# Attention scores on four 32-row strips, masks added by VectorE with the maximum, and a final sum of weighted rows

**Profile.** The page is one execution under the profiler, slowest core; times in us unless marked ns, Lnnn a source line. Parts: engine busy times, 40 slices in busy tenths (PEclk is TensorE's granted clock), DMA queues, the critical chain, the costliest instruction groups (busy, mean ns, idle before and its releaser), DMA issues.

```text
span 2505.3 us, 60929 instructions
## 1 busy us (share of the span) xinstructions
PE 2264.7 (90%) x17693; PEld 1865.3 (74%) x17693; DVE 1401.9 (56%) x3872; ACT 1237.1 (49%) x4595; POOL 1446.7 (58%) x2104
## 2 busy tenths in 40 slices
PE   4889999999999999999993488777799999999998
PEld 3777767777777777777782366666699999999966
DVE  6767256666666666666417522222455555555557
ACT  2555245656666666666420254444355555555500
POOL 6877356666666666666620377777555555555500
PEclk7999889999999999999965699999899999999955
DMA  7989640000000000000100011111122222222265
GB/s 161 185 175 175 289 151 0 0 0 0 0 0 0 0 0 0 0 0 0 33 1 0 21 53 51 53 53 51 55 66 68 67 67 67 67 67 67 63 202 174
DMA packets 150361, 155.40 MB, mean 62 GB/s; under 512 B 26529, under 2 KB 126685, under 8 KB 147997
## 3 DMA queue, kind: packets, MB, share of 16 engines
q1 hardware_dynamic: 131254, 116.26, 18.1%
q0 software_dynamic: 19072, 38.72, 4.9%
HBM read 91.47 MB, written 63.43 MB: 62 GB/s over the span
## 4 chain that ended last, share of the span: by engine, by line
PE 73%; POOL 10%; issue 8%; DVE 6%; DMA 2%; ACT 1%; DVEq 0%; SPq 0%; POOLq 0%; ACTq 0%
PE bank L1495 12%; PE bank L1514 11%; POOL slot_rows L1442 8%; PE bank L778 6%; PE bank L860 5%; PE bank L811 5%; PE bank L573 5%; PE bank L875 4%; PE bank L798 3%; PE bank L804 3%; PE bank L920 2%; PE bank L867 2%; PE bank L783 2%; PE bank L1610 2%; PE bank L1608 2%
## 5 line engine op out<-in xcount | busy, mean ns | idle before, releaser
L1571 POOL DMA_INDIRECT routed_rows<-xT x300 | 332.2, 1107 | 268.6 <-DVE xT L1558 180.7
L1524 ACT ACTIVATE xT<-bank,xT 128x128 f32<-128x128 f32 x1200 | 342.4, 369 | 267.8 <-PE bank L1495 267.8
L1034 ACT ACTIVATE work<-bank,work 128x128 f32<-128x128 f32 x1024 | 360.0, 387 | 88.5 <-DVE work L1083 88.5
L956 POOL TENSOR_SCALAR work<-work 128x128 f32<-128x128 f32 x768 | 271.2, 372 | 226.0 <-DVE work L1088 222.5
L1442 POOL DMA_INDIRECT slot_rows<-work x288 | 276.4, 960 | 203.3 <-DVE work L1427 124.8
L1535 DVE COPY xT<-region 128x1028 f32 x302 | 211.3, 700 | 247.1 <-issue 150.0
L1495 PE MATMUL bank<-xT 128*128 128x128 f32 x2408 | 336.4, 283 | 0.0
L1514 PE MATMUL bank<-xT 128*128 128x128 f32 x2400 | 317.7, 275 | 0.0
L1495 PEld LDWEIGHTS bank<-xT 128*128 128x128 f32 x2408 | 293.4, 192 | 15.7 <-DVE xT L1541 2.1
L1514 PEld LDWEIGHTS bank<-xT 128*128 128x128 f32 x2400 | 292.9, 192 | 0.0
L1096 DVE COPY region<-bank 128x512 f32<-128x512 f32 x256 | 177.1, 692 | 145.3 <-PE bank L860 145.3
(11 more groups left out here) (246 smaller groups left out, 4406.5 us busy)
## 6 DMA issues: line engine op xcount, KB each, us to landing
region<-in_x_dram SPq DMA_DIRECT2D x192, 196.0 KB
slot_rows<-region SPq DMA_DIRECT2D x16, 1225.5 KB, 20.9
xT<-slot_rows SPq DMA_DIRECT2D x302, 64.5 KB, 1.8
xT<-routed_rows SPq DMA_DIRECT2D x17, 1024.0 KB, 5.6
region<-in_L_ffn_re_w_dram SPq DMA_DIRECT2D x32, 256.0 KB, 5.5
routed_rows<-xT POOLq DMA_INDIRECT x300, 2.3
slot_rows<-work POOLq DMA_INDIRECT x288, 2.3
out_dram<-xT SPq DMA_DIRECT2D x17, 256.0 KB, 2.5
```

Source lines behind the costliest of these rows:

```text
L956: nc.gpsimd.tensor_scalar(p, p, rinv[:, n:n + 1], 0.0, ALU.mult, ALU.add).then_inc(norm_done, 1)
L1034: nc.scalar.activation(probs[r][:, j * MAIN:(j + 1) * MAIN], bank[r][:, j * MAIN:(j + 1) * MAIN], ACT.Exp, bias=nmax[:, n:n + 1], accum_ou ...
L1524: nc.scalar.activation(act_r[u % 2][:, k, :], bank[2 + u % 2][:, k * 128:(k + 1) * 128], ACT.Gelu, bias=tile_w[u % 3][:, 2 * HIDDEN + k:2 ...
L1571: nc.gpsimd.indirect_dma_start(routed_rows, bass.IndirectOffsetOnAxis(ap=y_to[u], axis=0), y_row[u], None).then_inc(y_sent[u], 16)
```

**Starting point.**

| | before |
|---|---|
| median of 3 runs | 2510.45 us (2506.39 to 2513.03) |
| the profiled execution: time, span | 2507.1 us, 2505.3 us |
| TensorE, VectorE, ScalarE, GpSimd busy | 90%, 56%, 49%, 58% |
| 600 to 900 us (attention): TensorE, VectorE, ScalarE, GpSimd busy | 297.71, 198.50, 184.73, 200.30 us |
| granted TensorE clock, 600 to 900 us | 1.00 |
| granted TensorE clock, 2400 to 2450 us (final sum) | 0.50 |
| data moved, 2400 to 2450 us | 203 GB/s |

**Computes.**

```python
Q = jnp.einsum('bhsi,hid->bhsd', xh, Wq)        # K, V alike; 16 heads, hd = 32
scores = jnp.einsum('bhsd,bhtd->bhst', Q, K)
scores = jnp.where(causal[None, None], -jnp.inf, scores)
A = jax.nn.softmax(scores, axis=-1)
F = jnp.einsum('bhst,bhtd->bhsd', A, V)
...
for e in range(E):                               # 16 experts, the 4 best per token
    routed = routed + combine[:, e:e + 1] * _mlp(x, re_w1[e], re_b1[e], re_w2[e], re_b2[e])
return routed + shared                           # shared: mean of two experts
```

**Patch.**

- Head sets are numbered anew, so that each set takes one strip of 32 rows of every group of four heads; a set's scores are four matmuls of 32 rows by 128 columns. The masks leave TensorE, and GpSimd's zeroed keys go. The tail scores become eight matmuls per bank, of 64 rows and 32 query columns, instead of four.
- VectorE adds the mask, negates, and takes the minimum, head by head, in one operation that writes to SBUF. ScalarE's exponentials read from there with scale -1.
- The turned sets 2 and 3 are copied by ScalarE: set 2 ahead of the tail exponentials, set 3 behind them.
- A token's weight travels with its dispatched row (130 values a row instead of 129), and the routed experts' output is multiplied by it where it was copied.
- In the last stage the four gathered rows are added over a whole group at once, two by GpSimd; the bias matmul has 128 rows, zeros beyond 18.

```diff
         def s_fill(pe, u):
             for g in range(QUADS):
-                for k in range(2):
-                    rows = slice(64 * k, 64 * k + 64)
-                    last = nc.tensor.matmul(bank[2 * (g // 2) + k][:, (g % 2) * 2 * MAIN:(g % 2 + 1) * 2 * MAIN],
-                                            qk[u][rows, g, 0:MAIN], k_own[rows, g, :, :], start=False, stop=(g % 2 == 1))
...
+                for r in range(SETS):
+                    rows = slice(HD * r, HD * r + HD)
+                    last = nc.tensor.matmul(bank[r][:, g * MAIN:(g + 1) * MAIN], qk[u][rows, g, 0:MAIN],
+                                            qk[u][rows, QUADS + g, 0:MAIN], start=(g == 0),
+                                            stop=(g == QUADS - 1))
+                    if g == QUADS - 1:
+                        last.then_inc(s_mm[r], 1)
...
                 for k in range(2):
-                    for a in range(2):
-                        last = nc.tensor.matmul(bank[6 + p][64 * a:64 * a + 64, k * SEQ:(k + 1) * SEQ],
...
+                    for g in range(QUADS):
+                        last = nc.tensor.matmul(bank[6 + p][BLOCK * g:BLOCK * g + BLOCK, k * SEQ:(k + 1) * SEQ],
+                                                q_tail[rows, g, 2 * p + k, :], qk[u][rows, QUADS + g, :],
...
                     st_fill(pe, w)
                     f_fill(1)
                     t_fill(2)
-                    mask_fill(pe, 0)
-                    mask_fill(pe, 1)
                     t_fill(3)
                     f_fill(2)
-                    mask_fill(pe, 2)
                     f_fill(3)
-                    mask_fill(pe, 3)
-                    pe.wait_ge(ko_ready, at(i, u, 2, 2 + 2))
-                    settle(pe)
                     s_fill(pe, w)
...
                     def exps(r):
-                        act.wait_ge(max_done, at(i, u, SETS, r + 1))
                         for j in range(OWN):
                             n = OWN * r + j
-                            nc.scalar.activation(probs[r][:, j * MAIN:(j + 1) * MAIN], bank[r][:, j * MAIN:(j + 1) * MAIN],
-                                                 ACT.Exp, bias=nmax[:, n:n + 1], accum_out=rsum[:, n:n + 1]).then_inc(exp_done, 1)
+                            p = probs[r][:, j * MAIN:(j + 1) * MAIN]
+                            act.wait_ge(max_done, at(i, u, HEADS, n + 1))
+                            nc.scalar.activation(p, p, ACT.Exp, bias=nmax[:, n:n + 1], scale=-1.0,
+                                                 accum_out=rsum[:, n:n + 1]).then_inc(exp_done, 1)
+                    def turn_copy(r):
+                        act.wait_ge(t_mm, at(i, u, SETS, r + 1))
+                        nc.scalar.copy(probsT[:, r, :, 0:MAIN], bank[r][:, :].rearrange("p (j s) -> p j s", j=OWN)).then_inc(ta_ev, 1)
...
                     v_tail_evac()
+                    turn_copy(2)
                     for p in range(2):
                         act.wait_ge(maxt_done, at(i, u, 2, 2 + p + 1))
                         tail_exps(p)
+                    turn_copy(3)
...
                 def maxes(r):
                     dve.wait_ge(s_mm[r], at(i, u, 1, 1))
-                    nc.vector.tensor_reduce(nmax[:, OWN * r:OWN * r + OWN], bank[r][:, :].rearrange("p (j s) -> p j s", j=OWN),
-                                            AX.X, ALU.max, negate=True).then_inc(max_done, 1)
+                    if not first:
+                        dve.wait_ge(t_mm, at(i, u, SETS, r + 1 - SETS))
+                    settle(dve)
+                    for j in range(OWN):
+                        n = OWN * r + j
+                        nc.vector.tensor_tensor_reduce(probs[r][:, j * MAIN:(j + 1) * MAIN], bank[r][:, j * MAIN:(j + 1) * MAIN],
+                                                       mask_main[:, 0, :], -1.0, 3.0e38, ALU.add, ALU.min,
+                                                       accum_out=nmax[:, n:n + 1]).then_inc(max_done, 1)
...
-                t_evac(2)
-                t_evac(3)
...
-            def output_of(r):
-                nc.vector.tensor_copy(y_row[r], bank[4 + r % 2][:, 0:D]).then_inc(r_ev, 1)
+            def output_of(r, copied):
+                dve.wait_ge(to_ready, copied)
+                nc.vector.tensor_scalar(y_row[r], bank[4 + r % 2][:, 0:D], y_end[r][:, 1:2], None, ALU.mult).then_inc(r_ev, 1)
...
-        combT = [carve_x(CT * 128, ALL_EXPERTS) for _ in range(2)]
+        combT = [carve_x(CT * 128) for _ in range(2)]
...
+                nc.vector.tensor_tensor(z[:, 0:n, 0, :], z[:, 0:n, 0, :], z[:, 0:n, 1, :], ALU.add).then_inc(y_step, 1)
...
+                nc.vector.tensor_tensor(o, z[:, 0:n, 0, :], bank[j % 2][:, 0:n * 128].rearrange("p (t d) -> p t d", t=n),
+                                        ALU.add).then_inc(y_step, 1)
...
+                nc.vector.tensor_tensor(o, o, z[:, 0:n, 2, :], ALU.add).then_inc(y_add, 1)
...
+        def final_pool(pool):
+            for j in range(CGROUPS):
...
+                nc.gpsimd.tensor_tensor(z[:, 0:n, 2, :], z[:, 0:n, 2, :], z[:, 0:n, 3, :], ALU.add).then_inc(z_pair, 1)
```

More of the change, by code:

```diff
@@ L48 @@
 ASSIGNED = PADDED * TOPK
-ROW = D + 1
+ROW = D + 2
 MASKED = -1e30
@@ L88, in build @@
         b1T = sb("b1T", [128, ALL_EXPERTS * FB])
-        b2_rows = sb("b2_rows", [ALL_EXPERTS, D])
+        b2_rows = sb("b2_rows", [128, D])
         work = sb("work", [128, 9600])
@@ L147, in fold_loads @@
                 sp.dma_start(wqkv_sb[:, :, c, :], w.rearrange("h i d -> i h d")).then_inc(attnw_in, 16)
-            wo_sets = wo_sb.rearrange("p (c e a n) -> p c a e n", c=2, a=2, e=2)
-            wo_quads = Wo.rearrange("p (c a e n) -> p c a e n", c=2, a=2, e=2)
-            for c in range(2):
-                for a in range(2):
-                    sp.dma_start(wo_sets[:, c, a, :, :], wo_quads[:, c, a, :, :]).then_inc(attnw_in, 16)
+            wo_sets = wo_sb.rearrange("p (r j d) -> p r j d", r=SETS, j=OWN)
+            wo_quads = Wo.rearrange("p (j r d) -> p r j d", r=SETS, j=OWN)
+            for r in range(SETS):
+                sp.dma_start(wo_sets[:, r, :, :], wo_quads[:, r, :, :]).then_inc(attnw_in, 16)
             sp.dma_start(bl_raw, bl).then_inc(attnw_in, 16)
@@ L158, in fold_loads @@
                          se_b1.rearrange("e (f p) -> (e f) p", p=128)).then_inc(ffnb_in, 16)
+            sp.wait_ge(b2_zero, 1)
             sp.dma_start(b2_rows[0:EXPERTS, :], re_b2).then_inc(ffnb_in, 16)
@@ L180, in setup_pool @@
             pool.wait_ge(zero_rows, 3)
+            nc.gpsimd.memset(b2_rows[:, :], 0.0).then_inc(b2_zero, 1)
         POOL_CONST = 6
+        b2_zero = sem("b2_zero")
         W_BANKS = -(-PATCH_STEPS // 4)
@@ L223, in fold_pe @@
                     if c == 2:
-                        g, q = 2 * (g // 2) + q // 2, 2 * (g % 2) + q % 2
+                        g, q = q, g
                     last = nc.tensor.matmul(bank[5][32 * q:32 * q + 32, c * QUADS + g:c * QUADS + g + 1],
@@ L729, in build @@
         q_tail = carve(HEADS * BLOCK).rearrange("p (g h s) -> p g h s", g=QUADS, h=QH)
-        parity = carve(2)
         assert wk[0] <= 9600, wk[0]
-        QZ_AT = W_ELEMS - HEADS * SEQ - 2 * QUADS * MAIN
-        k_own = region[:, QZ_AT:QZ_AT + 2 * QUADS * MAIN].rearrange("p (g e s) -> p g e s", g=QUADS, e=2)
+        QZ_AT = W_ELEMS - HEADS * SEQ
         probsT = region[:, W_ELEMS - HEADS * SEQ:].rearrange("p (r j s) -> p r j s", r=SETS, j=OWN)
-        wv_own = qkv_w[:, 2, :, :].rearrange("p (c a e b) d -> p a b c e d", c=2, a=2, e=2)
         mask_main = sb("mask_main", [128, OWN, MAIN], BF16)
@@ L742, in build @@
         qk_mm, qk_ev, v_mm, v_ev = sem("qk_mm"), sem("qk_ev"), sem("v_mm"), sem("v_ev")
-        xs_ready, qt_ready, ko_ready, vo_ready = sem("xs_ready"), sem("qt_ready"), sem("ko_ready"), sem("vo_ready")
+        xs_ready, qt_ready, vo_ready = sem("xs_ready"), sem("qt_ready"), sem("vo_ready")
         s_mm = [sem(f"s_mm{r}") for r in range(SETS)]
-        max_done, exp_done, t_mm, t_ev, f_mm, norm_done = (sem(n) for n in (
-            "max_done", "exp_done", "t_mm", "t_ev", "f_mm", "norm_done"))
+        max_done, exp_done, t_mm, t_ev, ta_ev, f_mm, norm_done = (sem(n) for n in (
+            "max_done", "exp_done", "t_mm", "t_ev", "ta_ev", "f_mm", "norm_done"))
         st_mm, maxt_done, expt_done, normt_done, tt_mm, tt_ev, tb_ev = (sem(n) for n in (
@@ L756, in head_of @@
         def head_of(r, j):
-            return QH * (2 * (r // 2) + j // 2) + 2 * (r % 2) + j % 2
+            return SETS * j + r
         def attn_masks_pool(pool):
@@ L788, in v_tail_fill @@
                 last = nc.tensor.matmul(bank[6][j * BLOCK:(j + 1) * BLOCK, 0:SETS * HD], xs[:, u, MAIN:MAIN + BLOCK],
-                                        wv_own[:, j // 2, j % 2, :, :, :], start=True, stop=True)
+                                        qkv_w[:, 2, SETS * j:SETS * j + SETS, :], start=True, stop=True)
             last.then_inc(v_mm, 1)
@@ L795, in st_fill @@
```

(103 more changed lines are left out.)

4 lines of the change are left out of this document (removed).

**Effect.** Slower: a run takes 1.9% more time than it did.

The kernel after the change takes 2557.53 us (2554.43 to 2561.74, 4 runs) against 2509.43 us before (2506.39 to 2513.03, 4 runs): a ratio of 1.0192, 95% interval 1.0172 to 1.0213. It is slower by 48 us.

| stretch | before | after | difference |
|---|---|---|---|
| start to the first score matmul | 338.5 | 345.1 | +6.6 |
| 64 images of attention | 897.2 | 985.5 | +88.4 |
| end of attention to the last stage | 1148.5 | 1148.7 | +0.1 |
| last stage | 121.1 | 75.7 | -45.3 |

What follows compares the result with a forecast made beforehand. TensorE was taken as almost always busy in attention, its order paced by VectorE. About 102 us lost there, against 20 us gained in the mean in the last stage, led to 2590 us, range 2460 to 2690.

Steps and rivals of the forecast that it cites:

- About 1.6 us per image, 102 us lost: Attention: each of the 64 images was expected to take about 1.6 us longer, 102 us in all.
- The two delays that the prediction names: Attention, per image: tail scores 1.1 us later behind VectorE's sixteen operations, last turned set about 0.7 us later on ScalarE.
- Sixteen VectorE operations, 4.6 us instead of 2.7: Attention: sixteen 128-column operations at 0.285 us replace four maxima, delaying the start of the tail scores by 1.1 us.
- The last copy 0.7 us later, net of the masks: End of an image: ScalarE's second copy follows four tail exponentials, so the last set is ready about 0.7 us later.
- VectorE paces TensorE's order: Attention: VectorE was held to pace TensorE's order, through a loop from score maxima to transposes and copies; an image takes 14.01 us.
- Some 35 us from the last stage if its clock rises: Last stage: full-height bias matmuls might raise TensorE's clock, saving some 35 us; little over half a chance, 20 us in the mean.
- The way to the other side: Whole kernel: VectorE operation about 0.2 us, 1 us per image won, last stage gains 35, 2410 us; faster given 0.27.

**Why the prediction was right in its direction and its size, and what it sized wrongly.**

The kernel became slower, 2557.53 us against 2509.43: attention lost 88 us, and the last stage won 45. The main cause of the slowdown is one place in ScalarE's order. Its copy of the fourth turned set (the exponentials of the last four heads, which TensorE transposes ahead of the value products) stood behind four tail exponentials, TensorE waited 1.48 us for it in every image, and after that wait its granted clock often fell from 1.00 to 0.50. With that copy moved ahead of the exponentials, and nothing else, the kernel took 2434.34 us: 123 us less, and 3.0% faster than before the change instead of 1.9% slower.

The price of an image, from 14.0 to 15.4 us, is made up from the traces (estimates: differences between timelines of single images, and for the clock the mean against a short image, one without half clock). The first two parts are told apart by a kernel with the change except that TensorE writes the masks and VectorE takes one maximum per set, as before: it took 8.40 us from scores to tail scores. What else it has in common with the kernel after on this stretch is put down to the first part.

| part | us per image |
|---|---|
| strip scores, 1.17 us long instead of 2.00, and what else changed there: scores to tail scores 8.82 before, 8.40 with masks and maxima put back | -0.42 |
| sixteen VectorE operations instead of four, and exponentials that read their results: 8.40 to 9.15 | +0.75 |
| tail scores to the fourth set's value products (two copies on ScalarE): 4.49 to 5.41 | +0.92 |
| no masks between those products and the next scores: 0.70 to 0.38 | -0.32 |
| half clock: mean 15.40 against 14.94 in a short image | +0.46 |

The times of before are those of one image of its trace, from scores at 801.22 to scores at 815.23 us, with the tail scores' mask and the fourth set's value products:

```profile
810.04 0.28 PE L795 MATMUL bank<-mask_tail,identb 128*128 128x284 bf16 x1
...
814.53 0.45 PE L875 MATMUL bank<-region,work 128*32 128x142 f32 x8
```

The last part holds a little more than the clock: with the wait filled by matmuls whose result nobody uses, and the clock at 1.00, the mean image took 15.01 us, so the clock alone is 0.39.

Point by point:

- *"About 1.6 us per image, 102 us lost."* Attention lost 88.4 us, 1.38 per image. The sum was near; its terms were not, and that it was near is in part luck: one term was too large by about 0.8 us, and half clock, worth 0.4 us or more, was not in it. The two delays that the prediction names, 1.1 and 0.7 us, also make 1.8 and not 1.6; it doesn't say what takes off the rest.
- *Sixteen VectorE operations, 4.6 us instead of 2.7, and a net delay of 1.1 us until the tail scores.* The term was too large: the net delay was 9.15 - 8.82 = 0.33 us. The estimate took 0.285 us per operation from an operation with two SBUF operands in the last stage; the new one, with one operand in PSUM, starts every 0.21 us. And the shorter scores, which stand on the same stretch, give 0.42 back.
- *The last copy 0.7 us later, net of the masks.* Measured 0.92 - 0.32 = 0.60 us. This was the mechanism, and nearly its size. The prediction gave it the smaller part of the loss, and held that VectorE paces TensorE's order; it is the larger part, since it also brings the clock down, and ScalarE's two copies are what TensorE waits for, 115.8 us in the 64 images.
- *The clock in attention was not in the sum.* It was 1.00 before the change, with TensorE almost never idle, and nothing in the sum asked what a new wait does to it. With six matmuls of 512 columns put into the wait, whose result nobody uses, the clock stayed at 1.00, attention took 24.7 us less in the trace, and the kernel took 2525.9 us, 32 less. The Trainium skill says, in "TensorE: Matmul & The Clock Gate", Part 1, that the engine's default state is the throttled one and that activity releases it. The wait followed by 0.50, and the 1.00 with the wait filled, agree with that; the last stage does not, where TensorE was busy in 50.00 of 50.00 us and stood at 0.50 with a bias matmul of 18 rows.
- *Some 35 us from the last stage if its clock rises, at little over half a chance.* It rose from 0.50 to between 0.94 and 1.00, and the stage went from 121.1 to 75.7 us. The forecast counted 20 of the 45 us. With the bias matmul on its 18 rows again, and all else of the change kept, the clock was 0.50 and the kernel took 2594.93 us, so the height of that matmul made the difference.
- *The way to the other side: an operation of about 0.2 us, its order keeping pace with the exponentials, 2410 us.* The operation does start every 0.21 us, and yet the kernel became slower, because the loss stood on ScalarE. With that order mended the kernel came to 2434 us, near what this way had promised but by other sums: an image won 0.3 us against before (13.71 from 14.02), not 1 us, and the last stage 46 us, not 35.

What stays open: why attention starts 6.6 us later after the change. In the five traced kernels that have the change, or most of it, it starts 5.6 to 11.8 us later than before. The stretch between attention and the last stage differs by up to 11 us among these five (1137.6 to 1148.7 us). It is short where the granted clock of the norm right behind attention was 0.90, and long where it was 0.63; why that clock differs was not tested.

**What to carry to other kernels.**

When work moves to another engine, its place in that engine's order counts more than its length: side by side, two copies of 0.6 us made TensorE wait 0.33 us per image, and 1.48 us more when one stood behind work that nobody was waiting for yet. Look for the instruction that another engine waits for, and put it ahead of the ones that are only early. And a new wait on a TensorE that was always busy can cost twice, once as the wait and once as the half clock behind it.

**What the runs showed of the hardware that was not expected.**

- A wait of 1.48 us per image, with another of 0.33 us just ahead of it, was enough for stretches at half clock in some images and not in others: the same block of matmuls took 1.72 us or 3.08 us.
- In the last stage TensorE was busy without a break and still stood at 0.50, as long as full-height matmuls took turns with matmuls of 18 rows. With zeros up to 128 rows, which add no result, it stood at 0.94 to 1.00.
- VectorE's normalisation of the fourth set, two SBUF operands of 512 columns, took 1.41 us after the change, 0.69 before, though the instruction is the same. Now it starts beside GpSimd's widening of the tail values:

```profile
803.73 1.04 POOL L929 TENSOR_TENSOR work<-work,head_rows 128x512 f32<-128x512 f32 x1
...
803.91 1.41 DVE L1113 TENSOR_TENSOR work<-work 128x512 f32<-128x512 f32 x1
```

GpSimd's operation ends at 804.77, and 0.69 us later would be 805.46; VectorE's ended at 805.32. The Trainium skill says, in "SBUF — State Buffer", section "SBUF: two separate sides", that a VectorE operation with two SBUF inputs and a GpSimd operation that reads SBUF take turns, and the second is blocked until the first ends. The rows above agree with it to 0.14 us. The trace of before goes against it: there the same VectorE operation took 0.69 us in the midst of two GpSimd operations that multiply keys in SBUF, from 810.45 to 812.30 us.

```profile
810.45 1.85 POOL L939 TENSOR_SCALAR region<-work 128x512 f32<-128x512 f32 x2
...
811.05 0.69 DVE L1121 TENSOR_TENSOR work<-work 128x512 f32<-128x512 f32 x1
```

So the cause of the 1.41 us is not shown: no run isolated it. It cost nothing on TensorE's side: in the short image it ended at 835.79 us, and TensorE's eight matmuls that turn the third and fourth sets ran from 835.43 us on without a break.
